# A 3x3 convolution of attention scores, taken over pairs of queries with four products in place of six

**Profile.** How to read it: one execution, slowest core, us unless ns; L and a number is a source line. 1 busy time by engine, 2 the same in 40 slices (tenths; PEclk the granted TensorE clock), 3 DMA queues, 4 the chain that set the end, 5 groups by cost and what they waited for, 6 DMA issues and landing times.

```text
span 7496.3 us, 118386 instructions
## 1 busy us (share of the span) xinstructions
PE 6719.7 (90%) x42014; PEld 5339.3 (71%) x42014; DVE 4111.9 (55%) x9175; ACT 2903.9 (39%) x7456; POOL 1089.8 (15%) x1187
## 2 busy tenths in 40 slices
PE   6699898989989899898999989899898998989899
PEld 3477686776867677686776867677686776867677
DVE  4554655556455555655556455555656556455555
ACT  1243434344243443434344243443434334243443
POOL 0210302102021110302102021110202102021110
PEclk7799999999999999999999999999999999999999
DMA  3001010010100001010010100001010010100001
GB/s 103 7 5 35 4 29 14 11 32 2 35 7 20 23 5 35 4 29 14 10 33 1 36 7 19 24 5 32 7 28 15 10 33 1 36 7 20 23 5 34
DMA packets 247042, 149.82 MB, mean 20 GB/s; under 512 B 14980, under 2 KB 244228, under 8 KB 246404
## 3 DMA queue, kind: packets, MB, share of 16 engines
q1 hardware_dynamic: 246404, 141.47, 7.3%
HBM read 131.44 MB, written 9.99 MB: 19 GB/s over the span
## 4 chain that ended last, share of the span: by engine, by line
issue 61%; PE 23%; DVE 9%; POOL 5%; ACT 2%; POOLq 0%; SPq 0%; DVEq 0%; DMA 0%; ACTq 0%
PE bank L458 4%; PE bank L469 4%; POOL e_cols L1459 2%; PE bank L661 2%; PE bank L633 2%; PE bank L612 2%; DVE h_cols L1247 2%; PE bank L580 2%; DVE ss L1234 1%; PE bank L619 1%; PE bank L712 1%; POOL rstd L1450 1%; DVE o_cols L1256 1%; PE bank L393 1%; PE bank L441 1%
## 5 line engine op out<-in xcount | busy, mean ns | idle before, releaser
L822 ACT ACTIVATE e_cols<-e_cols,mx 128x256 f32<-128x256 f32 (+1 forms) x2048 | 860.7, 474 | 1807.9 <-DVE mx L1161 1807.9
L712 PEld LDWEIGHTS bank<-qk_cols,h_cols 128*128 128x128 f32 x12288 | 1416.8, 192 | 196.3 <-issue 143.6
L712 PE MATMUL bank<-qk_cols,h_cols 128*128 128x129 f32 x12288 | 1505.0, 279 | 32.7 <-DVE h_cols L1367 12.0
L1159 DVE TENSOR_TENSOR e_cols<-bank,far_m 128x512 f32<-128x512 f32 x512 | 354.1, 692 | 1069.6 <-PE bank L712 1068.6
L1161 DVE TENSOR_REDUCE mx<-e_cols 128x2 f32<-128x512 f32 (+2 forms) x1152 | 736.2, 639 | 39.4
L458 PE MATMUL bank<-w_qkv,F 128*128 128x512 f32 x1536 | 685.1, 595 | 42.6 <-DVE h_cols L1247 31.6
L1474 POOL TENSOR_TENSOR h_cols<-h_cols,rotl 128x256 f32<-128x256 f32 x512 | 543.4, 1080 | 804.7 <-DVE h_cols L1247 804.7
L1450 POOL TENSOR_TENSOR rstd<-rstd,half 128x2 f32<-128x2 f32 x160 | 111.9, 699 | 3704.2 <-DVE rstd L1113 3704.2
L469 PE MATMUL bank<-F,w_w 128*128 128x256 f32 x2816 | 621.0, 379 | 23.4 <-DVE F L1146 23.4
L830 ACT COPY e_cols<-bank 128x512 f32<-128x512 f32 (+1 forms) x1024 | 581.0, 567 | 117.9 <-PE bank L619 107.0
L469 PEld LDWEIGHTS bank<-F,w_w 128*128 128x128 f32 x2816 | 527.0, 189 | 102.6 <-ACT F L813 30.0
(11 more groups left out here) (216 smaller groups left out, 10262.0 us busy)
## 6 DMA issues: line engine op xcount, KB each, us to landing
qk_cols<-tap_rows SPq DMA_DIRECT2D x512, 195.0 KB, 3.1
xin<-in_x SPq DMA_DIRECT2D x17, 512.0 KB, 3.5
out<-y SPq DMA_DIRECT2D x16, 512.0 KB
w_qkv<-in_L_ffn_wqkv SPq DMA_DIRECT2D x2, 1536.0 KB, 9.6
w_w<-in_w1p SPq DMA_DIRECT2D x2, 1408.0 KB, 13.4
ctxT<-in_ctxT SPq DMA_DIRECT2D x16, 154.0 KB, 3.1
tap_rows<-F SPq DMA_DIRECT2D x3, 514.0 KB, 7.2
w_w<-in_w2p SPq DMA_DIRECT2D x2, 768.0 KB, 13.3
```

The lines of the kernel that those rows point to most:

```text
L712: last = mm(b[:, i2 * T + lo:i2 * T + lo + P + 1], S0[:, (u + 1) % SR, jt, i2 * P + tap:i2 * P + tap + P], band[:, (u + 1) % BR, tap, jt:j ...
L822: last = f(e, e, ACT.Exp, bias=mx[:, u % ER, g:g + 1])
L1159: tt(e, b[:, 0:groups * width].rearrange("p (g n) -> p g n", g=groups), mask, ALU.add).then_inc(sm_masked, 1)
```

**Timings so far.**

- time, median of 3 runs: 7493.46 us (7490.6 to 7494.21)
- profiled execution, its time / span: 7498.2 / 7496.3 us
- mean granted TensorE clock: 0.949
- TensorE busy: matmul / weight load: 6719.7 us (90%) / 5339.3 us (71%)
- VectorE busy: 4111.9 us (55%)
- ScalarE busy: 2903.9 us (39%)
- GpSimd busy: 1089.8 us (15%)

**Computes.**

```python
B, T, D = x.shape                     # 32, 256, 256; H = 16 heads of hd = 16
attn = jnp.einsum('bhqd,bhkd->bhqk', q, k) * scale
...
kernels = jax.nn.softmax(kp.reshape(B, H, K1 * K2), axis=-1).reshape(B * H, 1, K1, K2)
attn0 = jnp.where(mask, 0.0, attn).reshape(1, B * H, T, T)
attn = lax.conv_general_dilated(attn0, kernels, window_strides=(1, 1), padding=((1, 1), (1, 1)),
    feature_group_count=B * H, dimension_numbers=('NCHW', 'OIHW', 'NCHW')).reshape(B, H, T, T)
attn = jnp.where(mask, -jnp.inf, attn)
p = jax.nn.softmax(attn, axis=-1)
out = jnp.einsum('bhqk,bhkd->bhqd', p, v)
```

**Change tried.** The convolution is taken over pairs of neighbouring queries. For two outputs of a three-tap filter over four inputs, four products suffice in place of six: GpSimd forms four combinations of each pair's inputs (`S4`, sums and differences), and the taps are combined once to match (`taps`, four rows a head). TensorE makes 8 matmuls a head in the source instead of 12, in two banks: `c3m` with the two middle products, `c3o` with the two outer ones. ScalarE copies half of `c3m` to `third`; VectorE adds and subtracts it, adds `c3o`, then adds the mask and takes a minimum in one operation for each half (the sign is turned, and the exponential takes scale -1). Even and odd queries lie apart in the rows, and the copy of the V product puts them back in order. The scores are issued four heads ahead, the transposes one head later, the V product one pair later, and `PT` has four buffers. Some work that is laid between the heads is moved by a few heads.

```diff
-ER, PR = 4, 3
+ER, PR = 4, 4
 SR = 3
 RING = 6
 BR = 4
+DR = 3
+NW = 4
+HUGE = 3e38
+AHEAD = 4
...
-        band = carve(qk_cols, 4 * NT * P, [P, BR, 3, GW])
+        band = carve(qk_cols, 4 * NT * P, [P, BR, NW, GW])
+        S4 = carve(o_cols, 0, [P, DR, NW, 2, P])
+        third = sb("third", [P, 2, T])
...
-                for u in range(-2, len(CONV) + 1):
-                    if u % 2 == 0 and u + 2 < len(CONV):
-
-                        pair = [(u + 2 + i, CONV[u + 2 + i][1], take(("s3", u + 2 + i), (s0_ready, u + 2 + i))) for i in range(2)]
-                        bb = CONV[u + 2][0]
+                for u in range(-AHEAD, len(CONV) + 3):
+                    if u % 2 == 0 and u + AHEAD < len(CONV):
+
+                        pair = [(u + AHEAD + i, CONV[u + AHEAD + i][1], take(("s3", u + AHEAD + i), (s0_ready, u + AHEAD + i))) for i in range(2)]
+                        bb = CONV[u + AHEAD][0]
                         for jt in range(2):
                             for n, h, b in pair:
                                 r = (h // 2) % 4
@@ -701,37 +710,34 @@
                                     last.then_inc(full_of(("s3", n)), 1)
                     if 0 <= u + 1 < len(CONV):
 
-                        b = take(("c3", u + 1), (e3_ready, u + 1))
                         pe.wait_ge(band_in[(u + 1) % BR], due(band_in[(u + 1) % BR], it, (u + 1) // BR))
-                        pe.wait_ge(s0_ready, due(s0_ready, it, u + 1))
-                        for i2 in range(2):
-                            n = 0
-                            for jt in range(2):
-                                for tap in range(3):
-                                    lo = jt * (P - 1)
-                                    last = mm(b[:, i2 * T + lo:i2 * T + lo + P + 1],
-                                              S0[:, (u + 1) % SR, jt, i2 * P + tap:i2 * P + tap + P],
-                                              band[:, (u + 1) % BR, tap, jt:jt + P + 1][:, ::-1],
-                                              start=n == 0, stop=n == 5, skip_group_check=True)
-                                    n += 1
-                        last.then_inc(full_of(("c3", u + 1)), 1)
-                    if 0 <= u < len(CONV):
-                        b = take(("t3", u), (pt3_ready, u))
-                        pe.wait_ge(p3_ready, due(p3_ready, it, u))
+                        pe.wait_ge(s4_ready, due(s4_ready, it, u + 1))
+                        for part, read in enumerate((pq_ready, base_ready)):
+                            w = ("c3m", "c3o")[part]
+                            b = take((w, u + 1), (read, u + 1))
+                            for j, n in enumerate(((1, 2), (0, 3))[part]):
+                                for jt in range(2):
+                                    lo = j * T + jt * (P - 1)
+                                    last = mm(b[:, lo:lo + P + 1], S4[:, (u + 1) % DR, n, jt, :], band[:, (u + 1) % BR, n, jt:jt + P + 1][:, ::-1],
+                                              start=j == 0 and jt == 0, stop=j == 1 and jt == 1, skip_group_check=True)
+                            last.then_inc(full_of((w, u + 1)), 1)
+                    if 1 <= u <= len(CONV):
+                        b = take(("t3", u - 1), (pt3_ready, u - 1))
+                        pe.wait_ge(p3_ready, due(p3_ready, it, u - 1))
                         for jt in range(2):
                             for i2 in range(2):
                                 last = tp(b[:, (jt * 2 + i2) * P:(jt * 2 + i2 + 1) * P],
-                                          E[:, u % ER, i2 * T + jt * P:i2 * T + (jt + 1) * P], ident[:])
-                        last.then_inc(full_of(("t3", u)), 1)
-                    if u >= 2 and u % 2 == 0:
-
-                        at = (u - 2) % H
-                        bb = CONV[u - 2][0]
+                                          E[:, (u - 1) % ER, i2 * T + jt * P:i2 * T + (jt + 1) * P], ident[:])
+                        last.then_inc(full_of(("t3", u - 1)), 1)
+                    if u >= 4 and u % 2 == 0:
+
+                        at = (u - 4) % H
+                        bb = CONV[u - 4][0]
                         if at == 0:
                             zs = [take(("z3", bb, hf), (zt_ready, 2 * bb + hf), ring=1) for hf in range(2)]
-                        pe.wait_ge(pt3_ready, due(pt3_ready, it, u - 1))
+                        pe.wait_ge(pt3_ready, due(pt3_ready, it, u - 3))
                         for jt in range(2):
-                            for n in (u - 2, u - 1):
+                            for n in (u - 4, u - 3):
                                 h = CONV[n][1]
                                 c, q = h % 4, h // 4
                                 last = mm(zs[q // 2][32 * c:32 * c + HD + 1, (q % 2) * T:(q % 2 + 1) * T],
@@ -739,15 +745,15 @@
                                           start=jt == 0, stop=jt == 1)
                         if at % 8 == 6:
                             last.then_inc(full_of(("z3", bb, at // 8)), 1)
-                    if u == H + 2:
...
+                def second_product(u):
+
+                    act.wait_ge(full_of(("c3m", u)), full_at(("c3m", u), it))
+                    if u >= 2:
+                        act.wait_ge(pq_ready, due(pq_ready, it, u - 2))
+                    copy(third[:, u % 2, :], bank_of(("c3m", u))[:, T:2 * T]).then_inc(third_ready, 1)
+
+                second_product(0)
+                for u in range(len(CONV) + 2):
+                    if u + 1 < len(CONV):
+                        second_product(u + 1)
                     if u < len(CONV):
-                        exponentials(u, u, 2, T, e3_ready, p3_ready)
-                    if u >= 1:
-                        turned(u - 1, ("t3", u - 1), P, pt3_ready)
-                    if u % 8 == 1 and u > 8:
-                        heads_out((u - 9) // 8)
-                    if u == H + 5:
+                        exponentials(u, u, 2, T, e3_ready, p3_ready, sign=-1.0)
+                    if u >= 2:
+                        turned(u - 2, ("t3", u - 2), P, pt3_ready)
...
+            tt(kp[:], kp[:], wide(km[:, 1, :], [B, H, 9], 2), ALU.mult).then_inc(kg_dve, 1)
+            dve.wait_ge(kg_dve, own(kg_dve, it))
+            ts(taps[:, :, 0, :], kp[:, :, 0:3], -1.0, None, ALU.mult)
+            v.tensor_copy(taps[:, :, 3, :], kp[:, :, 6:9])
+            tt(outer[:], kp[:, :, 0:3], kp[:, :, 6:9], ALU.add).then_inc(kg_dve, 1)
+            dve.wait_ge(kg_dve, own(kg_dve, it))
+            tt(taps[:, :, 1, :], outer[:], kp[:, :, 3:6], ALU.add)
+            tt(taps[:, :, 2, :], kp[:, :, 3:6], outer[:], ALU.subtract).then_inc(kg_dve, 1)
+            dve.wait_ge(kg_dve, own(kg_dve, it))
+            ts(taps[:, :, 1, :], taps[:, :, 1, :], -0.5, None, ALU.mult)
+            ts(taps[:, :, 2, :], taps[:, :, 2, :], 0.5, None, ALU.mult).then_inc(kp_ready, 1)
...
+                def kept_scores(n):
+                    dve.wait_ge(full_of(("s3", n)), full_at(("s3", n), it))
+                    b = bank_of(("s3", n))
+                    if n >= SR:
+                        dve.wait_ge(s4_ready, due(s4_ready, it, n - SR))
+                    tt(S0[:, n % SR, :, 1:T + 1], b[:, :].rearrange("p (j i) -> p j i", j=2), keepT[:], ALU.mult).then_inc(s0_ready, 1)
+
+                for u in range(-AHEAD, len(CONV)):
+                    if u < 0 and u % 2 == 0:
+                        kept_scores(u + AHEAD)
+                        kept_scores(u + AHEAD + 1)
                     if 0 <= u + 1 < len(CONV):
-                        dve.wait_ge(full_of(("c3", u + 1)), full_at(("c3", u + 1), it))
-                        b = bank_of(("c3", u + 1))
-                        softmax_input(u + 1, b, 2, T, far[:], e3_ready)
+                        n = u + 1
+                        e = E[:, n % ER, :].rearrange("p (a k) -> p a k", a=2)
+                        dve.wait_ge(full_of(("c3m", n)), full_at(("c3m", n), it))
+                        dve.wait_ge(third_ready, due(third_ready, it, n))
+                        for i, op in enumerate((ALU.add, ALU.subtract)):
+                            last = tt(e[:, i, :], bank_of(("c3m", n))[:, 0:T], third[:, n % 2, :], op)
+                        last.then_inc(pq_ready, 1)
+                        dve.wait_ge(full_of(("c3o", n)), full_at(("c3o", n), it))
+                        dve.wait_ge(pq_ready, due(pq_ready, it, n))
+                        tt(E[:, n % ER, :], E[:, n % ER, :], bank_of(("c3o", n))[:, :], ALU.add).then_inc(base_ready, 1)
+                    if 0 <= u + 1 < len(CONV):
+                        dve.wait_ge(base_ready, due(base_ready, it, n))
+                        v.memset(fence[:], 0.0)
+                        for i in range(2):
+                            last = v.tensor_tensor_reduce(e[:, i, :], e[:, i, :], far[:, i, :], 1.0, HUGE, ALU.add, ALU.min, mx[:, n % ER, i:i + 1])
+                        last.then_inc(e3_ready, 1)
```

(98 more changed lines are left out.)

3 lines of the change are left out of this document (1 added, 2 removed).

**Predicted.** The prediction took VectorE and its waits to bound the convolution stage at 3.9 us a head: 256 us gained, less 96 us for the deeper pipeline, leaves 160 us, hence 7335 us, range 7080 to 7560.

**After the run.** About level: a run takes 0.44% more time than it did.

The changed kernel takes 7526.7 us (median of 6 runs, 7521.68 to 7532.1) against 7493.84 us of the kernel before in the same comparison: a ratio of 1.0044, 95% interval 1.0031 to 1.0056. It is 0.4% slower, a small loss that is clear of the scatter. The forecast was 7335 us and faster.

What follows compares the result with a forecast made beforehand.

Steps and rivals of the forecast that it cites:

- TensorE drops from 4.4 to 3.4 us a head: Convolution stage: a head's TensorE instructions go from 24 to 16, removing 1.0 us and leaving 3.4 us.
- the single rate of 3.9 us for every head: Convolution stage: 3.9 us a head, bound by VectorE and its waits; 0.5 x 512 heads = 256 us gained.
- The ring of banks: Convolution stage: four banks a head from a ring of six; VectorE idles about 1 us a pair of heads.
- VectorE beside GpSimd: VectorE's work in the convolution stage: 3.1 us a head, with three waits on its own results.
- What binds: Convolution stage: TensorE sets the pace at about 4.4 us a head before; VectorE and its waits at 3.9 after.
- GpSimd itself: GpSimd's combinations: 2.7 to 4.3 us a head; at 4.3 or more, a head takes 4.5, about 7630 us; slower 0.25.
- The fill: Deeper pipeline, GpSimd stage ahead of the first head and longer tail: about 6 us in each of 16 steps, 96 us.

**Why the prediction was wrong.**

It said: TensorE drops from 4.4 to 3.4 us a head, VectorE with its waits then binds at 3.9 us in each of 512 heads, which gains 256 us; a longer fill takes 96 us of that, and 160 us are left: 7335 us, faster with a chance of 0.68. The kernel took 7526.7 us, 0.4% slower than before. The time lies just inside the stated range of 7080 to 7560 us, but the direction was wrong.

The step that failed is the single rate of 3.9 us for every head. A head without other work between takes 3.6 us, better than forecast; the heads that carry other work, for which the prediction has no term, take up to 10.7 us. The convolution's instructions of a step took 138.9 us from first to last before and 138.7 us after, where 16 us less were forecast.

The main cause: the gain on TensorE is real, and it is spent in the heads that carry other work. If every head took 3.6 us, a step would save 25 us and the kernel 400 us. Instead TensorE had no matmul under way for 18.5 us a step between the first products of heads 0 and 31, where it was 1.3 us before. The other 7 us or so are matmuls that took longer, as an estimate from traces: with banks given out otherwise the same number of instructions kept TensorE busy for 111.4 us a step, here for 118.5, at a mean granted clock of 0.95 against 0.91. TensorE's waits have two sources. For each, a run took away about half of the waits or more, though each of these runs changed a second thing as well.

1. **The ring of banks.** The prediction charged the ring of six with about 1 us of VectorE's time for every pair of heads, evenly, because the products of every second head wait for a bank until VectorE has read the scores. In undisturbed pairs the ring cost nothing (7.2 us a pair, TensorE without a gap). That wait did come, for 1.5 to 2.1 us, in three heads of a step where VectorE is held up by other work. And from head 20 on, eight takes for the next layer's start, of which the forecast says nothing, hold banks of the ring until VectorE or ScalarE has read them: in the time of head 22 the scores waited 3.1 us for such a bank, in that of head 27 the transposes 3.5 us, and the middle products of head 25 waited 1.0 us. The last ten heads of a step took 52.1 us, where the kernel before took 45.4, with TensorE idle for 10.7 of them. With the bank that is free soonest given out from there on (and a seventh bank while the V product leaves it empty), the same work took 43.2 us, 5.6 of them idle, and the kernel 7385.22 us, 141 us less; with it throughout, 7345.33 us. Order and seventh bank were not separated.

2. **VectorE beside GpSimd.** VectorE was put at 3.1 us a head, from durations of operations that ran with GpSimd idle. (One of these, 639 ns for the row maximum, is a mean over three shapes; the full-width one took 686 ns.) Measured, the durations of its operations add up to 3.6 us: 0.68 + 2 x 0.42 + 0.69 + 2 x (0.58 + 0.08) + 0.06. But neighbours overlap in the trace, and with overlaps counted once VectorE is busy with them for 3.1 us a head. So the total came out as forecast by luck: overlaps made up for the term that was off, the addition with a minimum. It took 582 ns for each half with GpSimd at work and 420 ns with GpSimd's combinations left out; VectorE's busy time then was 2.8 us a head, TensorE's idle time in heads 0 to 21 fell from 7.8 to 4.0 us, and the kernel took 7333.81 us, 193 us less. About 32 us of these are the start of the stage, where the products wait for GpSimd itself. In the trace one of these operations takes 1.25 us and ends 0.2 us after GpSimd's operation. When one of its operands came from a bank it took 418 ns with GpSimd at work. The Trainium skill, page "SBUF — State Buffer", section "Who interferes with whom", says that a VectorE instruction with two SBUF inputs contends with a GpSimd instruction that reads SBUF, and that one with at most one such input, outside VectorE's 2-port modes, does not. The 582, 420 and 418 ns agree with it.

3. **What binds.** VectorE was to bind at 3.9 us. In undisturbed heads it was TensorE, at 3.6 us (the forecast for it was 3.4): leaving out GpSimd's work sped VectorE up and left these pairs at 7.2 us. VectorE matters where other work of its own comes between the heads. The 4.4 us for the kernel before, from which the gain of 0.5 us was counted, is 4.3 by its own row (138.9 us for 32 heads).

4. **GpSimd itself** was named as the strongest danger, with 4.3 us a head or more. Its operations took 2 x 0.67 + 1.19 = 2.5 us, under the lower bound of the estimate. It cost time through VectorE and through the start of the stage, not by its own pace.

5. **The fill** was put at 6 us a step. The start, from the first load of the V projection's weights to the first convolution product, grew from 6.2 to 8.5 us, and the end, from the last convolution product to the first product of the feed-forward, from 12.4 to 13.4 us, means of the 16 steps: 3.3 us together. The term was too large, in the favourable direction.

The granted clock goes with both sources: it was 1.00 over the stage before, and 0.51 to 0.85 in some windows after gaps of the changed kernel. A run that put useless products into the last heads held it at 1.00 in three of them, which took 0.2 us more each, and was 95 us slower in all; so the 7 us a step above stay an estimate.

Both remedies together (mask added by TensorE, so that VectorE's fused operation reads a bank and a full-width addition of 0.69 us falls away, and banks given out by who is free soonest) gave 7219.96 us, 3.7% below the kernel before. TensorE's idle time was then 3.6 us a step. That is a gain which the change made possible and did not bring.

**What to carry to other kernels.**

When buffers are handed out in turn, look at the stretch where other work takes from the same ring: a buffer held for that work until a busy engine has read it can stop the engine that fills the next one, and handing out the buffer that is free soonest adds no work. When GpSimd is given work beside a busy VectorE, cost VectorE's operations with two operands in SBUF anew, and give one of them an operand in a bank if that can be had. A sum by mean durations can at best hold for the undisturbed unit of work, and it counts overlapping operations twice; check the units that carry something else separately.

**What the runs showed of the hardware.**

- VectorE's 128x256 addition with a minimum, both operands in SBUF: 420 ns with GpSimd all but idle, 582 ns mean and up to 1255 ns with it at work; with one operand in a bank 418 ns, 423 at most, beside the same GpSimd work. Beside that work a full-width addition of two SBUF operands took 755 ns, one with a bank operand 688 ns.
- GpSimd's strided operations were no slower than its plain ones of the kernel before: 666 ns for 128x256 with every second element read (plain: 724 ns), and 1185 ns for 128x512 (plain: 1268 ns).
- In one place, behind 8 us of which TensorE was busy for 5.28, the granted clock went from 1.00 to 0.51 in the next 8 us, and a group of sixteen products from 2.05 to 3.81 us; behind 8 us with 5.58 busy it stayed at 1.00.
